# A tree of experts in an audio tower: deep paths as products with subsets of three turns, differences in the weights, and a written merge order

## The chip, the cores and the metric

The kernel runs on one core of a Trainium2 chip. The metric is the time of one execution on the device in microseconds, median of several runs. TensorE (PE) multiplies matrices, VectorE (DVE) and ScalarE (ACT) do elementwise work, SyncE (SP) issues transfers. Each engine takes its own instructions strictly in the order of its program; semaphores make it wait for others.

## The reference

32 sequences of 256 steps with 64 features go through a tokenizer (a convolution with stride 2) and four layers, each of an attention and a feed-forward part. What matters here is the feed-forward part of the third layer, a tree of 255 nodes in levels 0 to 7 with 64x64 weights `w2s`. A token starts at node 0; at each node the sign of its score x·w1s[node] says whether it goes to the left child (2n+1) or the right one (2n+2). The output is

```
out = x + sum over the 8 nodes n on the token's path of
          gelu(score[n]) * (x @ w2s[n] + b2s[n])
```

All other parts (two mixtures of experts, three attentions, and a product-key memory at the end) are as in the kernel before.

## The kernel before

The tokens are split into 8 groups of 4 sequences (512 tokens). Everything up to the fourth attention runs in a loop over groups: `group(nc, front, back)` emits the front of group g+1 (tokens, attention, mixture, attention, mixture, attention: `FRONT`) together with the back of group g (`layer2_tree` and `layer3_attention`: `BACK`). Ahead of the loop the first front runs alone, after it the last back. Then comes the product-key memory, which the change doesn't touch.

Every layer has a program for PE, ACT and DVE, a Python generator. Each `yield` gives a due time, and the instructions up to the next `yield` are a step. `in_order` merges the steps of front and back by these due times, the back's stretched by `STRETCH = 1.2`. The merged order is the order of the engine's program.

The tree works on paths. `m.path` holds blocks of 512 tokens in fp16, one for each node of a level, where a token that isn't on that path is zero. For one level, `m.turn[:, d]` is 1 where the token turns right. A step of `grow` on DVE makes the right children of up to four paths (`RUN`) as products with the turn (line 1287) and the left children as what is left, path minus right child (line 1284). PE multiplies each path with the weights of its node and sums a level in one PSUM bank (line 1081). Weights are there twice, as an fp16 high part and a low part, and the token too, so that one matmul of 128 rows does both. Of the last levels the kernel works by quarters: level 5's children for four paths, then only the right turns of the last level (`last`), where the leaf's weights for the right side were replaced at loading by the difference between right and left leaf, so that the left child needn't be made.

A level's end is a chain: ACT copies the sum of the level (line 1235), PE folds high and low with `m.halves` (line 1148, into bank 4), ACT multiplies by the level's gate (line 1245), PE adds it to bank 3 (line 1154). At the very end DVE adds bank 3 to the back's stream (line 1324).

`load_weights` brings the tree's weights in 16 pieces of 16 nodes into 8 buffers, half on SP's queue and half on ACT's. ACT makes the high part (line 959), DVE the low part (line 988); for the second half of the pieces DVE first makes the differences (line 986) and ACT waits for them.

In the front the steps that come up are the token product (line 325), the residual additions that end the layers (line 357 for the tokens, 443, 614, 694, 614 again and 911), the mixture's hidden steps (493), spreads of expert weights (500), weightings (611) and outputs (505), and in the last attention scores (782), maxima (877), exponentials (838) and mixes (794), eight turns of them.

Of the kernel before, what the change touches and what calls it, by code (L numbers as in the profile page):

```python
# [15 lines left out]

# [14 lines left out]
T = T_IN // 2  # L31
# [10 lines left out]
QUARTERS = 8  # L42
QUARTER = 2 ** (TREE_DEPTH - 2) // QUARTERS
WPIECE = 4 * QUARTER
# [51 lines left out]
def lay_out(inp):  # L96
# [63 lines left out]
    last = 2 ** (TREE_DEPTH - 1)  # L160
    order = [node(level, j) for level in range(TREE_DEPTH) for j in range(2 ** level)] + [NODES]
    for q in range(QUARTERS):
        for leaf in (0, last):
            for side in (0, last // 2):
                order += [node(TREE_DEPTH, q * QUARTER + j + side + leaf) for j in range(QUARTER)]
# [750 lines left out]
def load_weights(nc, m, pack, wide, tree_w2):  # L916
# [6 lines left out]
    loaded, wide_loaded, cleared, high, low, ready = (m.sem("weights_" + x) for x in (  # L923
        "packed", "wide", "constants", "high", "low", "differences"))
    columns = sum(split_columns().values())
    stage_wide = m.shared[:, 0:columns]
    buffers = 8
# [8 lines left out]
    with nc.Block() as block:  # L936
# [12 lines left out]
        def _(a):  # L949
# [13 lines left out]
        def _(v):  # L963
            v.memset(m.front_stream.nT[F:FB, :], 1.0)
# [29 lines left out]
def growth():  # L994

    steps = []
    for level in range(TREE_DEPTH - 2):
# [3 lines left out]
    for q in range(QUARTERS):  # L1006
        for side in ("right", "left"):
            for at in range(q * QUARTER, (q + 1) * QUARTER, RUN):
                steps.append((side, TREE_DEPTH - 2, at, RUN))
            for at in range(q * QUARTER, (q + 1) * QUARTER, RUN):  # L1010
                steps.append(("last", side, at, RUN))
    return steps


def layer2_tree(nc, m, g):
# [16 lines left out]
    made, level_done, last_used, level_copied, folded, level_gated, added, own = (m.sem("l2t_" + x) for x in (  # L1032
        "paths", "level_products", "leaves_used", "products_copied", "levels_folded", "levels_gated", "levels_added", "dve"))
# [4 lines left out]
    bank = (6, 7, 5, 6, 7, 5, 6, 7)  # L1038
    levels = TREE_DEPTH + 1
    steps = growth()  # L1040
    sides = 2 ** (TREE_DEPTH - 2)
    chunks_of_last = [x for x in steps if x[0] == "last"]
# [7 lines left out]
    done = [17.5, 24.5] + [2.5 + max(due[x] for x in steps if x[1] == d - 1 and x[0] == "left") + 0.1 * 2 ** d for d in range(2, 6)]  # L1050
    done += [grown + 1.5, grown + 2.5]
    turns_at = [16 + 1.2 * d for d in range(TREE_DEPTH)]

    def places(kind, level, at, n):

        if kind == "last":
            parents = (at, at + n) if level == "left" else (sides + at % (2 * QUARTER), sides + at % (2 * QUARTER) + n)
            first = sides + 2 * QUARTER + chunks_of_last.index((kind, level, at, n)) % 3 * RUN
            return slice(first, first + n), slice(*parents)
        if kind == "left":  # L1060
            return slice(at, at + n), slice(at, at + n)
        first = at + 2 ** level if level < TREE_DEPTH - 2 else sides + at % (2 * QUARTER)
        return slice(first, first + n), slice(at, at + n)

    def count(kind, level, at):

        return 1 + next(i for i, x in enumerate(steps) if x[0] == kind and x[1] == level and x[2] <= at < x[2] + x[3])

    def tensor(pe):
# [13 lines left out]
        def level(d):  # L1083

            half = 2 ** d // 2
            for j in range(2 ** d):
                if d and (j % RUN == 0 or j == half):
                    made_by = count("left", d - 1, j) if j < half else count("right", d - 1, j - half)
                    yield max(due[steps[made_by - 1]] + 1.4, done[d] - 1.5 - 0.2 * (2 ** d - j))
                    if j == 0 and d >= 3:  # L1090
                        pe.wait_ge(level_copied, d - 2)
# [5 lines left out]
        def quarter(q, side):  # L1097

            d = TREE_DEPTH - 1
            first, final = q == 0 and side == "right", q == QUARTERS - 1 and side == "left"  # L1100
            for j in range(QUARTER):
                at = q * QUARTER + j
                if j % RUN == 0:
                    yield due[side, d - 1, at, RUN] + 1.4
                    if first and j == 0:
                        pe.wait_ge(level_copied, 5)
                    pe.wait_ge(made, count(side, d - 1, at))
                place = 2 ** d - 1 + at + (sides if side == "right" else 0)
                path = at if side == "left" else sides + at % (2 * QUARTER)
                ins = node(d, place, path, first and j == 0, final and j == QUARTER - 1)  # L1110
            if final:
                ins.then_inc(level_done, 1)


# [5 lines left out]
            for j in range(QUARTER):  # L1120
# [6 lines left out]
                if j % RUN == RUN - 1:  # L1127
                    ins.then_inc(last_used, 1)
# [1144 lines left out]
```

## Time and profile before

| | |
|---|---|
| median of 3 runs | 4626.07 us (4624.74 to 4629.13) |
| profiled execution, its own time | 4625.2 us |
| its span | 4623.4 us, 54635 instructions |
| PE busy | 4115.9 us (89%) |
| DVE busy | 3260.1 us (71%) |
| ACT busy | 2172.1 us (47%) |
| mean granted PE clock | 0.917 |

Busy times are of the whole span, of which the product-key memory takes more than half; the tree and the merged loop lie in the first 1900 us. PE's busy time counts a matmul from its start to its end, and matmuls overlap. The granted clock is a share of 2.4 GHz; 0.5 is the lower of its two levels, 1.2 GHz.

### The profile page before, as it was taken

To read this page: it belongs to the slowest core of one execution; us is meant where nothing else is said; L and a number is where in the kernel's file an instruction comes from. 1 tells how busy PE (TensorE), PEld (TensorE's weight loads), DVE (VectorE), ACT (ScalarE), POOL (GpSimd) and SP (SyncE) were. 2 spreads that over 40 slices of the span, in tenths; PEclk is the share of its full clock that TensorE was granted. 3 is DMA by queue.
4 is the path that set the end of the run, shared out by engine and by line. 5 is a ranking of instruction groups with operands and counts; after the bars stand their busy time and mean duration, and the time that the engine had idled before them with its cause. 6 is when DMAs were issued, how large, how long until landed. Compare 5 with 4: busy or idle time off the path is not lost. (4 is left out here: it accounts for less than half of the span.)

```text
span 4623.4 us, 54635 instructions
## 1 busy us (share of the span) xinstructions
PE 4115.9 (89%) x18144; PEld 2261.7 (49%) x18144; DVE 3260.1 (71%) x8891; ACT 2172.1 (47%) x3711; POOL 128.1 (3%) x268
## 2 busy tenths in 40 slices
PE   2687979797979798489999999999999999999998
PEld 1445545555554545245555455555455555455554
DVE  4375757575666666467777777777778777777786
ACT  2233333333343332145555555555555555555555
POOL 0000000000000000000000000000000000000000
PEclk9888779696878788689999999999999999999999
DMA  4000000000000000010000000000000000000000
GB/s 111 6 1 7 1 7 1 7 1 7 1 7 1 7 1 6 8 38 5 4 23 4 4 23 5 4 23 5 4 23 5 4 23 4 23 5 5 23 4 11
DMA packets 24623, 51.78 MB, mean 11 GB/s; under 512 B 11136, under 2 KB 19584, under 8 KB 22912
## 3 DMA queue, kind: packets, MB, share of 16 engines
q1 hardware_dynamic: 23680, 45.87, 3.2%
q8 instruction: 163, 2.67, 0.2%
q10 hardware_dynamic: 640, 2.10, 0.2%
q14 instruction: 140, 1.15, 0.1%
HBM read 46.91 MB, written 1.05 MB: 10 GB/s over the span
## 5 line engine op out<-in xcount | busy, mean ns | idle before, releaser
L1632 PE MATMUL ps<-wts,table 128*128 128x512 f32 x4096 | 1929.8, 594 | 0.0
L1706 ACT ACTIVATE exps<-ps,shift 128x1024 f32<-128x1024 f32 x1024 | 1139.0, 1113 | 1086.6 <-PE ps L1618 1086.6
L1751 DVE SCALAR_TENSOR_TENSOR wts<-ps,exps 128x1024 f32<-128x1024 f32 x1024 | 1254.1, 1225 | 544.3 <-issue 176.2
L1632 PEld LDWEIGHTS ps<-wts,table 128*128 128x128 f32 x4096 | 781.2, 191 | 643.7 <-issue 497.8
L1618 PE MATMUL ps<-mixes,sel 128*128 128x512 f16 x2048 | 616.0, 383 | 27.1 <-issue 14.4
L1081 PE MATMUL ps<-path,tree_w 128*128 128x512 f16 x2040 | 503.5, 393 | 19.3 <-ACT path L1223 8.8
L1618 PEld LDWEIGHTS ps<-mixes,sel 128*128 128x128 f16 x2048 | 185.7, 100 | 354.5 <-issue 312.4
L1081 PEld LDWEIGHTS ps<-path,tree_w 128*128 128x128 f16 x2040 | 196.7, 102 | 264.6 <-DVE path L1287 34.4
L1287 DVE TENSOR_TENSOR path<-path,turn 128x2048 f16<-128x2048 f16 (+2 forms) x264 | 307.7, 1182 | 4.8 <-DVE path L1284 0.2
L611 DVE TENSOR_TENSOR room<-room,ps 128x512 f32<-128x512 f32 x96 | 66.0, 687 | 190.6 <-PE ps L500 190.6
L1284 DVE TENSOR_TENSOR path<-path 128x2048 f16<-128x2048 f16 (+2 forms) x136 | 153.2, 1142 | 42.0 <-PE ps L1081 41.2
L1728 POOL COPY x<-input_all 128x512 f16<-128x512 f16 x66 | 40.2, 609 | 3962.0 <-POOLq L2244 1961.4
L505 PE MATMUL ps<-packed,room 128*128 128x64 f32 x768 | 133.2, 333 | 0.0
L505 PEld LDWEIGHTS ps<-packed,room 128*128 128x128 f32 x768 | 121.1, 241 | 24.2 <-issue 23.2
L1691 ACT COPY mixes<-ps 128x1024 f16<-128x1024 f16 x130 | 130.4, 1003 | 3.7 <-PE ps L1594 3.7
L838 ACT ACTIVATE room<-ps,l2max 128x128 f32<-128x128 f32 x256 | 90.2, 368 | 83.9 <-DVE l2max L878 83.9
L280 ACT ACTIVATE front_std<-front_var 128x4 f32<-128x4 f32 x56 | 11.5, 206 | 233.2 <-DVE front_var L267 233.1
L877 DVE TENSOR_REDUCE l2max<-ps 128x4 f32<-128x512 f32 x64 | 44.1, 689 | 106.4 <-PE ps L782 106.4
L1235 ACT ACTIVATE product<-ps 128x512 f32<-128x512 f32 x64 | 37.5, 600 | 167.4 <-PE ps L1081 167.4
L1594 PEld LDWEIGHTS ps<-ident,split 128*128 128x128 f16 x1040 | 69.4, 98 | 85.0 <-issue 73.0
L561 ACT ACTIVATE room<-ps,packed 128x512 f32<-128x512 f32 x96 | 66.4, 692 | 82.0 <-PE ps L493 82.0
L1767 DVE MATCH_REPLACE8 rest<-top,sc 128x64 f32<-128x64 f32 x528 | 104.4, 209 | 0.0
(274 smaller groups left out, 5038.6 us busy)
## 6 DMA issues: line engine op xcount, KB each, us to landing
table<-table_dram SPq DMA_DIRECT2D x9, 2048.0 KB, 7.7
front<-head_dram SPq DMA_DIRECT2D x66, 128.0 KB, 2.1
path<-tree_w_dram SPq DMA_DIRECT2D x24, 256.0 KB, 12.2
room<-win_dram SPq DMA_DIRECT2D x9, 640.0 KB, 3.9
path<-tree_w_dram ACTq DMA_DIRECT2D x8, 256.0 KB, 18.4
path<-wide_dram SPq DMA_DIRECT2D x1, 1920.0 KB, 9.6
packed<-pack_dram SPq DMA_DIRECT2D x1, 1774.0 KB, 16.6
wo<-head_dram SPq DMA_DIRECT2D x64, 16.0 KB, 2.0
```

The lines of the kernel that those rows point to most:

```text
L505: last = pe.matmul(m.ps[:, 2, b * F:(b + 1) * F], act[:, u, b * T:(b + 1) * T], w2[:, u * F:(u + 1) * F], start=False, stop=u == units - 1 ...
L838: a.activation(pr[:, r, b, k, :], m.ps[:, score_bank(i), c * T:(c + 1) * T], ACT.Exp, bias=m.l2max[:, pair, 4 * r + c:4 * r + c + 1], scal ...
L1081: return pe.matmul(m.ps[:, bank[d], :], m.tree_w[:, place, :], m.path[:, path, :], start=first, stop=last)
L1284: ins = v.tensor_tensor(m.path[:, out, :], m.path[:, parents, :], m.path[:, rights, :], ALU.subtract)
L1287: ins = v.tensor_tensor(m.path[:, out, :], m.path[:, parents, :], spread(m.turn[:, turn, :], 1, n), ALU.mult)
L1594: last = pe.transpose(out[:, (i * GS + b) * T:(i * GS + b + 1) * T], m.split16[:, 2 * pair + i, b, :], m.ident16[:])
L1618: ins = pe.matmul(m.ps[:, c % 4, :], m.sel[:, e * 128:(e + 1) * 128], m.mixes[:, u % 2, c // SELECTORS, :], start=True, stop=True)
L1632: pe.matmul(m.ps[:, 4 + u % 2, :], m.table[:, table, c * 128:(c + 1) * 128], m.wts[:, (u * CHUNKS + c) % RING, :], start=c == 0, stop=c == ...
L1691: a.copy(m.mixes[:, q, 2 * pair:2 * pair + 2, :].rearrange("p i t -> p (i t)"), m.ps[:, 6, :].bitcast(F16)).then_inc(s["mixes"], 1)
L1706: a.activation(m.exps[:, at, :].rearrange("p k t -> p (k t)"), m.ps[:, at, :].rearrange("p k t -> p (k t)"), ACT.Exp, bias=m.shift[:, 0:1] ...
L1751: v.scalar_tensor_tensor(flat(m.wts[:, at, :]), flat(m.ps[:, sums, :]), 0.0, flat(m.exps[:, sums, :]), ALU.is_ge, ALU.mult).then_inc(s["we ...
L1767: last = v.match_replace(out=m.rest[:, i, :], in_to_replace=m.top[:, i, 0:8], in_values=self.scores_by_half(q)[:, i, :], imm_value=LOWEST)
```

## The change

Levels 0 to 3 are grown as before, which gives the 16 paths of level 4 (`BASE = 4`). Deeper paths are no longer made for each node. For each run of four base paths, seven blocks are made: the products of these paths with every subset of the three turns 4, 5 and 6. A path of level 5 to 7 is an alternating sum of such products, and the signs are moved into the weights: at loading, the weights of a level are replaced by differences, right minus left, once for every turn below level 4. So all nodes of the deep levels are still one matmul each. The products go into a ring of 8 blocks of four paths (`CHUNK_RING`); the semaphore `used` says that PE is done with a block. The weights come in 8 pieces of 32 nodes in 4 buffers, and every piece but the first gets one to three differences. The fold of a level goes into the level's own PSUM bank, and the levels' banks are dealt out over four instead of three. The merge of front and back follows a string for each engine, `f` for a step of the front and `b` for one of the back.

```
+BASE = TREE_DEPTH - 3
+RUNS = 2 ** BASE // RUN
+SUBSETS = ((4,), (4, 5), (4, 5, 6), (4, 6), (5,), (5, 6), (6,))
+CHUNK_RING = 8
+WPIECE = 32
...
-    buffers = 8
+    buffers = 4
...
-                if i < pieces // 2:
-                    a.wait_ge(piece_loaded[i % buffers], 32 * (i // buffers + 1))
+                if i == 0:
+                    a.wait_ge(piece_loaded[0], 32)
                 else:
-                    a.wait_ge(ready, i - pieces // 2 + 1)
+                    a.wait_ge(ready, i)
...
-                if i >= pieces // 2:
+                if i:
+
                     v.wait_ge(piece_loaded[i % buffers], 32 * (i // buffers + 1))
-                    left, right = stage[:, i % buffers, 0:WPIECE // 2], stage[:, i % buffers, WPIECE // 2:WPIECE]
-                    v.tensor_tensor(right, right, left, ALU.subtract).then_inc(ready, 1)
+                    turns = i.bit_length()
+                    for turn in range(turns):
+                        inner = RUN * 2 ** (turns - 1 - turn)
+                        by = stage[:, i % buffers].rearrange("p (a k n) f -> p a k (n f)", k=2, n=inner)
+                        ins = v.tensor_tensor(by[:, :, 1], by[:, :, 1], by[:, :, 0], ALU.subtract)
+                        if turn < turns - 1:
+                            link(ins)
+                    ins.then_inc(ready, 1)
...
+    return steps + [("times", subset, q, RUN) for q in range(RUNS) for subset in SUBSETS]
...
-    bank = (6, 7, 5, 6, 7, 5, 6, 7)
+    bank = (6, 7, 5, 4, 6, 7, 5, 4)
...
+        def chunk(q, subset, first):
+
+            for d in range(BASE + 1, TREE_DEPTH + 1):
+                if subset and subset[-1] >= d:
+                    continue
+                turns = range(BASE, d)
+                place = 2 ** d + (q * 2 ** (d - BASE) + sum((t in subset) << d - 1 - t for t in turns)) * RUN
+                last = q == RUNS - 1 and subset == (d - 1,)
+                if q == 0 and not subset:
+                    pe.wait_ge(level_gated, d - 3)
+                for j in range(RUN):
+                    ins = node(d, place + j, first + j, q == 0 and not subset and j == 0, last and j == RUN - 1)
+                if last and d < TREE_DEPTH:
+                    ins.then_inc(level_done, 1)
+            if subset:
+                ins.then_inc(used, 1)
...
-                    if d:
-                        pe.wait_ge(level_gated, d)
                     for b in range(GS):
-                        last = pe.matmul(m.ps[:, 4, b * F:(b + 1) * F], m.product[:, d % 2, b * T:(b + 1) * T], m.halves[:],
+                        last = pe.matmul(m.ps[:, bank[d], b * F:(b + 1) * F], m.product[:, d % 2, b * T:(b + 1) * T], m.halves[:],
...
+                if kind == "times":
+                    chunk = chunks.index((kind, level, at, n))
+                    if chunk == 0:
+                        v.wait_ge(made, len(steps) - len(chunks))
+                    if chunk == CHUNK_RING - 3:
+                        v.wait_ge(level_done, 4)
+                    if chunk >= CHUNK_RING:
+                        v.wait_ge(used, chunk - CHUNK_RING + 1)
+                    if len(level) > 1:
+                        v.wait_ge(made, count("times", level[:-1], at))
+                        parents = slots("times", level[:-1], at)
+                    else:
+                        parents = slice(at * RUN, (at + 1) * RUN)
+                    v.wait_ge(bit_copied, level[-1] + 1)
+                    ins = v.tensor_tensor(m.path[:, slots(kind, level, at), :], m.path[:, parents, :],
+                                          spread(m.turn[:, level[-1], :], 1, n), ALU.mult)
...
+ORDER = {
+    "tensor":
+        "bbbbbbfbbbbbbbbbbfbfffbbbbfbfbbbbbfbbffbbbbbfbfbffbfbbffbffbfffbbbbfbfbfbbbfbfbbbbbbbfbbfbfbfbfbffbf"
+        "fffffffffffffffffffbbbbfbbbbbfbfffbfffffbfbbffbbbffbbffbbbbbbbbbbbbffbbbffbbbfffbfb",
+    "scalar":
+        "bbbbbbfbbbbbbbffbfbbfbbbfbbfffbbffffffffffffffbbfffffffffbbffbbbffbffbffbbfbbfbbbbfbfbbfbf",
+    "vector":
+        "bbfffbbbbfbbbbfbfbfbfbfbbbbffbbbfffbfbfbfbfbbbbbbbfbfbffbffbfbbbbfbbfbbffbfffbbbbffbfbffffffffffffff"
+        "bbffbffffffbffbbffbbffbbbbffbbbbbbfffbfffbffbf",
+}
...
-STRETCH = 1.2
...
+        streams = {"f": stream(front), "b": stream(back)}
+
+        for which in "fb" + (ORDER[engine] if front and back else "fb" * 1000):
+            for _ in streams[which]:
+                break
+        assert not [rest for rest in streams.values() for _ in rest]
```

## Rows read from the trace of the kernel before

**Rows 1.** Busy time of each engine in stretches (instructions); granted clock, DMA share, GB/s.
```profile
673.40:892.80 219.40, 182.21 (x979) 112.62 (x979) 141.86 (x357) 76.41 (x193) 0.00 (x0) 0.82 0.01 4
...
1836.00:1846.00 10.00, 10.00 (x48) 4.49 (x46) 9.86 (x9) 0.00 (x0) 0.00 (x0) 1.00 0.01 2
...
814.70:824.70 10.00, 10.00 (x43) 7.53 (x43) 2.82 (x5) 1.62 (x3) 0.00 (x0) 0.58 0.01 2
```
**Rows 2.** DVE in order of time, first front alone: start, us, instruction.
```profile
60.95 1.49 DVE L325 TENSOR_TENSOR room<-room,packed 128x1280 f32<-128x1280 f32 x1 [1.20 <-DMA room<-win_dram]
...
232.59 0.42 DVE L911 TENSOR_TENSOR back_h<-front_h,ps 128x256 f32<-128x256 f32 x1 [2.09 <-PE ps L809]
```
**Rows 3.** DVE in order of time, third pass of the loop: layers' ends, mixtures, next start.
```profile
674.69 0.60 DVE L262 BATCH_NORM_STATS2 back_stats<-back_h 128x6 f32<-128x64 f32 x4 [4.66 <-issue]
...
687.94 0.42 DVE L357 SCALAR_TENSOR_TENSOR front_h<-front_n,n 128x256 f32<-128x256 f32 x1
...
708.74 0.42 DVE L443 TENSOR_TENSOR front_h<-front_h,ps 128x256 f32<-128x256 f32 x1 [1.16 <-PE ps L407]
...
750.92 0.41 DVE L614 TENSOR_TENSOR front_h<-front_h,ps 128x256 f32<-128x256 f32 x1
...
773.17 0.86 DVE L694 SCALAR_TENSOR_TENSOR front_h<-ps,front_rstd,front_h 128x64 f32<-128x64 f32 x4 [0.49 <-PE ps L657]
...
804.48 0.69 DVE L611 TENSOR_TENSOR room<-room,ps 128x512 f32<-128x512 f32 x1 [3.31 <-PE ps L500]
...
825.74 0.42 DVE L614 TENSOR_TENSOR front_h<-front_h,ps 128x256 f32<-128x256 f32 x1 [2.65 <-PE ps L505]
...
847.04 0.68 DVE L877 TENSOR_REDUCE l2max<-ps 128x4 f32<-128x512 f32 x1
...
888.29 0.42 DVE L911 TENSOR_TENSOR back_h<-front_h,ps 128x256 f32<-128x256 f32 x1 [3.77 <-PE ps L809]
...
893.43 0.60 DVE L262 BATCH_NORM_STATS2 back_stats<-back_h 128x6 f32<-128x64 f32 x4 [4.72 <-issue]
```
**Rows 4.** All engines in order of time, loading of the weights.
```profile
10.32 3.40 ACT L953 ACTIVATE wide_weights<-path 128x3840 f16<-128x3840 f32 x1 [2.82 <-DMA path<-wide_dram]
13.75 4.16 DVE L967 SCALAR_TENSOR_TENSOR wide_weights<-path,wide_weights 128x3840 f16<-128x3840 f32 x1 [11.83 <-ACT wide_weights L953]
...
23.48 1.06 ACT L959 ACTIVATE tree_w<-path 128x1024 f16<-128x1024 f32 x1 [9.76 <-DMA path<-tree_w_dram]
...
25.15 1.06 ACT L959 ACTIVATE tree_w<-path 128x1024 f16<-128x1024 f32 x1 [0.61 <-DMA path<-tree_w_dram]
...
58.53 1.22 DVE L988 SCALAR_TENSOR_TENSOR tree_w<-path,tree_w 128x1024 f16<-128x1024 f32 x1 [1.12 <-ACT tree_w L959]
```
**Rows 5.** ACT and DVE in order of time, third pass: a table load, two single instructions.
```profile
692.68 1.28 ACT L1216 ACT_TABLE_LOAD   x1
...
693.97 1.06 ACT L1216 ACTIVATE path<-path 128x1024 f32<-128x1024 f32 x1
...
704.69 1.23 DVE L1315 TENSOR_TENSOR path<-path 128x1024 f32<-128x1024 f32 x1
```
**Rows 6.** Costliest groups, the tree on DVE: busy us, mean ns, idle before.
```profile
L1287 DVE TENSOR_TENSOR path<-path,turn 128x2048 f16<-128x2048 f16 (+2 forms) x264 | 307.7, 1182 | 4.8 <-DVE path L1284 0.2
...
L1284 DVE TENSOR_TENSOR path<-path 128x2048 f16<-128x2048 f16 (+2 forms) x136 | 153.2, 1142 | 42.0 <-PE ps L1081 41.2
```
**Rows 7.** PE in order of time, third pass: tree matmuls, spreads of the second mixture.
```profile
748.64 6.21 PE L1081 MATMUL ps<-path,tree_w 128*128 128x512 f16 x28
...
806.24 0.39 PE L500 MATMUL ps<-weightsT,twice 16*128 16x512 f16 x1
...
808.03 0.39 PE L500 MATMUL ps<-weightsT,twice 16*128 16x512 f16 x1
```
**Rows 8.** PE and DVE in order of time: a turn of the last attention.
```profile
872.73 1.15 PE L782 MATMUL ps<-room 32*128 32x128 f32 x8
...
873.92 0.69 DVE L877 TENSOR_REDUCE l2max<-ps 128x4 f32<-128x512 f32 x1 [0.39 <-PE ps L782]
...
875.27 1.06 PE L794 MATMUL ps<-room 128*32 128x128 f32 x8 [0.36 <-DVE room L888]
...
878.56 0.69 DVE L877 TENSOR_REDUCE l2max<-ps 128x4 f32<-128x512 f32 x1 [3.34 <-PE ps L782]
```

More of the change, by code:

```diff
@@ L17 @@
+import itertools
 from contextlib import ExitStack
@@ L158, in node @@
         return at
[L160 to L165, printed above, removed]
+    order = [node(level, j) for level in range(BASE + 1) for j in range(2 ** level)] + [NODES]
+    for level in range(BASE + 1, TREE_DEPTH + 1):
+        turns = [range(2)] * (level - BASE)
+        for q in range(RUNS):
+            for taken in itertools.product(*turns):
+                order += [node(level, q * RUN + j + sum(x << BASE + i for i, x in enumerate(taken))) for j in range(RUN)]
     w2s = np.concatenate([inp["L2_ffn_w2s"], np.zeros((1, F, F), f)], 0)
@@ L1001, in growth @@
     steps = []
-    for level in range(TREE_DEPTH - 2):
+    for level in range(BASE):
         for kind in ("right", "left"):
@@ L1049, in layer2_tree, with slots @@
     grown = at
[L1050 to L1051 removed]
+    done = [17.5, 24.5] + [2.5 + max(due[x] for x in steps if x[1] == d - 1 and x[0] == "left") + 0.1 * 2 ** d
+                           for d in range(2, BASE + 1)]
+    done += [2.5 + due["times", subset, RUNS - 1, RUN] for subset in ((4,), (5,), (6,))]
     turns_at = [16 + 1.2 * d for d in range(TREE_DEPTH)]
[L1054 to L1063, printed above, removed]
+    def slots(kind, level, at):
+        if kind == "times":
+            first = 2 ** BASE + chunks.index((kind, level, at, RUN)) % CHUNK_RING * RUN
+            return slice(first, first + RUN)
+        return at if kind == "left" else at + 2 ** level
     def count(kind, level, at):
[L1067 removed]
+        return 1 + next(i for i, x in enumerate(steps) if x[0] == kind and x[1] == level and
+                        (x[2] == at if kind == "times" else x[2] <= at < x[2] + x[3]))
     def tensor(pe):
@@ L1132, in paths @@
         def paths():
-            for d in range(3, TREE_DEPTH - 1):
+            for d in range(3, BASE + 1):
                 yield from level(d)
-            for q in range(QUARTERS):
-                for side in ("right", "left"):
-                    yield from quarter(q, side)
+            for q in range(RUNS):
+                yield max(due["times", SUBSETS[0], q, RUN], done[BASE] - 1, done[BASE - 1] + 4.6)
+                chunk(q, (), q * RUN)
+                for subset in SUBSETS:
+                    yield due["times", subset, q, RUN] + 1.4
+                    pe.wait_ge(made, count("times", subset, q))
+                    chunk(q, subset, slots("times", subset, q).start)
@@ L1491, in group, with steps, stream @@
 def group(nc, front, back):
-    def steps(eng, part):
-        def stream(layers, stretch):
+    def steps(eng, engine, part):
+        def stream(layers):
             for start, layer in layers:
-                for due in part(layer)(eng):
-                    yield due if due == LAST else (start + due) * stretch
-        for _ in in_order(stream(back, STRETCH), stream(front, 1)):
-            pass
+                yield from part(layer)(eng)
+        streams = {"f": stream(front), "b": stream(back)}
[3 more added lines that the diff above has]
+        assert not [rest for rest in streams.values() for _ in rest]
     with nc.Block() as block:
```

98 lines of the change are left out of this document (23 added, 75 removed).

## The prediction

> **What bounds the kernel now.** I read the windows first, then VectorE's timeline layer by layer. In one pass of the merged loop, front of group g+1 with back of group g, PE is busy 182 of 219 us, DVE 142, ACT 76, and PE is granted 0.82 of its clock [rows 1]: no engine is full. The front alone runs its six layers in 172.1 us (60.95 to 233.01) [rows 2]; in the loop, with the back between, its layers from the first attention on end at 709.16, 751.33, 774.03, 826.16 and 888.71, and the next pass begins at 893.43, 218.7 us after 674.69 [rows 3]. A pass is the front's chain, lengthened by what of the back stands ahead of it in the in-order queues. The last tree, without a front, runs PE full, 48 instructions in 10 us [rows 1]. The weights' load ends at 59.75 in a chain of difference, ACT, DVE, next piece [rows 4].
>
> **Weights' load.** 8 pieces of 128x2048 replace 16 of 128x1024, in 4 buffers for 8, with the same bytes. ACT takes 1.06 at 1024 and 3.40 at 3840, the low part on DVE 1.22 and 4.16 [rows 4]: at 2048 that is 1.89 and 2.29. A difference works on half a piece, 1024 values, 1.23 [rows 5]; piece 0 has none, piece 1 one, 2 and 3 two, 4 to 7 three. ACT needs the differences, the low part needs ACT, and DVE takes the next difference only after it: nothing overlaps. Piece 0 lands with twice the bytes, where the second piece does now, about 25.1 (the first ACT instruction is at 23.48, and pieces land some 1.7 apart). Then 4.2, 5.4, twice 6.7 and four times 8.0: the end is at 79.9. **+20.1.** Ends of the range: 22.8 if ACT and low part simply double, 17 if chained differences overlap and piece 0 lands at 23.5. Later pieces are asked for when their buffer is free, 18 us and more before the chain needs them.
>
> **DVE's tree work.** 50 instructions a tree become 38: 33 products stay 33, 17 differences become 5. The means are 1182 and 1142 ns [rows 6], and the 12 that go are of the full form, four of level 4 and eight of level 5: 12 x 1.2 = 14.4 us a tree. TensorE keeps 255 tree matmuls: 31 down to level 4, then four runs of 12 + 12 + 8 + 4 + 4 + 8 + 4 + 4 = 56. Since DVE idles 77 us of a pass, the 14.4 are worth between nothing and 14.4 a pass; the order decides. So I follow the order strings step by step, with t = 0 at 674.69 and durations of this trace.
>
> *Tokens and first attention.* On DVE the back's scale now stands before the front's first product: moments, root and scale to 2.7, token product, sum and moments (5.9) to 8.6, the back's low, compare and two bits (3.1) to 11.7, variance 12.5, four bits 15.05. The token root on ACT comes behind the gelu and two table loads: 11.6 + 1.28 + 1.06 + 1.28 + 0.2 = 15.4. Scale, last bit, activation: 19.7, where it ended at 13.7 (688.36 [rows 3]). The attention I take at 20.6, near the 20.8 it has now, because gate transposes and bias products cross ahead of its mixing: end at 40.3 for 34.5. **5.8 later.**
>
> *First mixture.* Normalization, turn, router, exp and first gelu, with 16 matmuls of level 4 and an addition, bring PE to the second hidden step at 53.0. From there PE's queue sets the end: 40 tree matmuls at 0.216 (28 in 6.21 less the last one's drain [rows 7]) 8.6, three hidden steps and the weights' turn 2.2, spreads, outputs, one fold and one addition 8.2. End at 72.4 for 76.6.
>
> *Attention of layer 1.* 28 tree matmuls, 6.05 us, stand ahead of its transposes, which could start at 76 and start at 78. 40 more lie in the gaps where it waits for ACT and DVE. It ends at 92.2 for 99.3.
>
> *Second mixture.* 52 matmuls, 11.2 us, hold its turn until 102.2, its input being ready at 99.4; 12 stand between logits and first hidden step. First weighting at 118.8 for 129.8. Now the stretch from there to the layer's end takes 21.7 us, 804.48 to 826.16 [rows 3], with folds, gates and additions of the tree between its units and the clock at 0.58 [rows 1]. In the new order no back step stands there: a unit with a hidden step repeats in 1.79 [rows 7], one without in some 1.35, and eight units with their ends take 12.6. End at 131.4 for 151.5.
>
> *Attention of layer 2.* It places the last 20 tree matmuls and the last sums; 18.3 to its first scores, 18.6 now. Its turns cost 1.15 + 0.1 + 0.69 + 0.66 + 1.06 = 3.7 when nothing intervenes, 4.6 as shown [rows 8]; from the first maximum to the end is now 41.7 [rows 3]. In the new order most queries stand where PE waits for maximum and scale, but one gap holds twelve steps of the back's attention, some 6 us. I get 35.4 from first maximum to end, at 186.3.
>
> The loop's edge stays 4.7: 191.0 a pass. For half-clock stretches and waits that the walk leaves out I add 4: 195, **23.7 less a pass**, 166 in seven. Ends: 3.3 less, if only the second mixture's stretch gains its 9.1 and the start loses 5.8; 35 less, if those 4 don't come and all eight turns run at 3.7.
>
> ScalarE's table loads: the new order has 14 a pass for 12. A load takes 1.28 and its function starts right at its end, 692.68 to 693.97 [rows 5]. The Trainium skill (ScalarE: Activation LUTs, What ACT_TABLE_LOAD costs) puts a drain of some 1380 ns beside it, 2.66 us a switch; this trace shows no such drain. By the row the two loads ahead of the token root make the scale wait 0.4; by the page it is 2.8 more a pass, 20 in all, and the time an estimated 4495.
>
> *First front alone:* unchanged. *Last tree alone:* PE is full, so DVE's 14.4 are worth nothing but around level 4, whose four differences no longer stand ahead of the deep levels: -4 (0 to -14).
>
> The profiled execution took 4625.2 (span 4623.4 and 1.8 around it), 0.9 under the median 4626.07. 4625.2 + 20.1 - 166 - 4 = **4475**.
>
> **Rivals.** *The ring holds the front (slower).* With eight chunks in the ring DVE waits for PE, and the front's DVE steps queue behind. The tightest place: the third run's (4, 5, 6) chunk waits until the second run's (4, 5) is used, at 84.0, and is made at 85.2, where the maximum behind it is wanted at 85.1. From 72 to 131 PE runs 164 tree matmuls; each at half clock costs 0.216 more, and DVE and front wait for them. If all run so, the pass is 195 + 35 = 230, the run 4625 + 20 + 79 - 4 = 4720. For it: the clock falls in busy stretches too (0.58 beside a full PE [rows 1]). Against: PE is denser here than now. It decides from about 100 such matmuls on, as the pass has to gain over 2.3 to pay the load.
> *The front runs free.* Front alone 172.1 and 6 for edge and entry are 178: 41 less a pass, 4625 + 20 - 287 - 4 = 4354. Against: 28 and 52 tree matmuls ahead of its transposes, and the start 5.8 later.
> *DVE's work alone counts:* were DVE the bound, 14.4 less a tree, eight trees, and the load: 4625 + 20 - 115 = 4530. Against: DVE's idle 77 us.
> *The change doesn't do what it says:* the matmul count could rise; 255 is counted above, so this is excluded.
>
> **Numbers.** The forecast's kind (a pass gains 14 to 32; 4417 to 4543) 0.66; the front nearly free (below 4417) 0.08; half the gain, DVE's rival in it (to 4610) 0.13; next to nothing (to 4635) 0.05; ring or clock take it all (over 4635) 0.08. Time 4475, range 4410 to 4610. A measurement tells 0.2% (9 us) from no change: faster 0.87, same 0.05, slower 0.08.
>
> **What would show it.** Load's end near 80; 304 DVE instructions that make paths for 400; passes near 195; first attention's end near t = 40, second mixture's weightings ended within 13 us of the first one's start. A pass of 215 or more with DVE waiting for PE ahead of products is the ring; passes right and the load at 60 make the time 20 too high. What makes me wrong first is the stretch from 72 to 131, which holds most of the gain.

## The result, and the profile after

The changed kernel takes 4443.56 us, median of 4 runs (4434.03 to 4451.12), against 4625.4 of the kernel before on the same chip: a ratio of 0.9607 [0.9582, 0.9631], faster by 3.9%. The profiled execution took 4449.38 (span 4447.6, mean granted clock 0.936 for 0.917). Its difference lies in these stretches; a pass goes from its first instruction on VectorE to that of the next pass.

| | before | after | difference | predicted |
|---|---|---|---|---|
| weights' load and first front (start of the first pass) | 234.62 | 261.04 | +26.4 | +20.1 |
| seven passes | 1529.83 | 1334.92 | -194.9 (27.8 each) | -166 (23.7 each) |
| last back, to its addition to `h_all` | 129.06 | 120.72 | -8.3 | -4 |
| the rest | | | +1.0 | 0 |
| sum, profiled execution | 4625.2 | 4449.4 | -175.8 | -150 |

Three passes of the changed kernel: stretch, its length, then each engine's busy time (instructions), granted clock, DMA share, GB/s. VectorE has 346 instructions for 357 and 129 us for 142 [rows 1]; TensorE has the same 979.

```profile
261.04:447.78 186.74, 163.54 (x979) 103.52 (x979) 128.84 (x345) 80.16 (x196) 0.00 (x0) 0.89 0.01 5
447.78:639.18 191.40, 168.56 (x979) 106.86 (x979) 128.87 (x346) 79.00 (x195) 0.00 (x0) 0.87 0.02 5
639.18:834.12 194.94, 171.85 (x979) 109.93 (x979) 128.87 (x346) 78.99 (x195) 0.00 (x0) 0.85 0.01 4
```

The work is the same in the three and the lengths are not; what goes with the lengths is the granted clock (0.89, 0.87, 0.85), to which the experiments come back. Clock and gaps also share the gain. Between the third pass before [rows 1] and the second pass here, the time in which TensorE does nothing falls from 37.2 to 22.8 us, and the same 979 matmuls take 168.56 us for 182.21 at a granted clock of 0.87 for 0.82. VectorE in order of time, second pass (start, duration, instruction), the lines that answer to [rows 3]:

```profile
447.78 0.60 DVE L265 BATCH_NORM_STATS2 back_stats<-back_h 128x6 f32<-128x64 f32 x4 [5.03 <-issue]
...
467.20 0.42 DVE L360 SCALAR_TENSOR_TENSOR front_h<-front_n,n 128x256 f32<-128x256 f32 x1
...
483.89 0.42 DVE L446 TENSOR_TENSOR front_h<-front_h,ps 128x256 f32<-128x256 f32 x1 [1.07 <-PE ps L410]
...
512.93 0.42 DVE L617 TENSOR_TENSOR front_h<-front_h,ps 128x256 f32<-128x256 f32 x1
...
531.92 0.85 DVE L697 SCALAR_TENSOR_TENSOR front_h<-ps,front_rstd,front_h 128x64 f32<-128x64 f32 x4
...
558.27 0.69 DVE L614 TENSOR_TENSOR room<-room,ps 128x512 f32<-128x512 f32 x1 [7.18 <-PE ps L503]
...
564.58 0.69 DVE L614 TENSOR_TENSOR room<-room,ps 128x512 f32<-128x512 f32 x1 [0.66 <-PE ps L503]
565.93 0.69 DVE L614 TENSOR_TENSOR room<-room,ps 128x512 f32<-128x512 f32 x1 [0.67 <-PE ps L503]
567.95 0.69 DVE L614 TENSOR_TENSOR room<-room,ps 128x512 f32<-128x512 f32 x1 [1.33 <-PE ps L503]
570.38 0.69 DVE L614 TENSOR_TENSOR room<-room,ps 128x512 f32<-128x512 f32 x1 [1.74 <-PE ps L503]
573.99 0.42 DVE L617 TENSOR_TENSOR front_h<-front_h,ps 128x256 f32<-128x256 f32 x1 [2.92 <-PE ps L508]
...
593.49 0.69 DVE L880 TENSOR_REDUCE l2max<-ps 128x4 f32<-128x512 f32 x1
...
612.73 0.68 DVE L880 TENSOR_REDUCE l2max<-ps 128x4 f32<-128x512 f32 x1
621.61 0.69 DVE L880 TENSOR_REDUCE l2max<-ps 128x4 f32<-128x512 f32 x1 [0.39 <-PE ps L785]
...
634.08 0.42 DVE L914 TENSOR_TENSOR back_h<-front_h,ps 128x256 f32<-128x256 f32 x1
639.18 0.61 DVE L265 BATCH_NORM_STATS2 back_stats<-back_h 128x6 f32<-128x64 f32 x4 [4.68 <-issue]
```

Counted from the pass's start, the front's layers end at 19.8, 36.5, 65.6, 85.0, 126.6 and 186.7. Held against the forecast's steps:

| | forecast | measured |
|---|---|---|
| tokens end | 19.7 | 19.8 |
| first attention ends | 40.3 | 36.5 |
| first mixture ends | 72.4 | 65.6 |
| attention of layer 1 ends | 92.2 | 85.0 |
| second mixture, first weighting | 118.8 | 110.5 |
| second mixture ends | 131.4 | 126.6 |
| last attention, first maximum | 151 | 145.7 |
| last attention ends | 186.3 | 186.7 |

The blocks of tree matmuls that the forecast put ahead of the two transpositions are there, in TensorE's order of time (the interval is the same pass; between them 40 more matmuls in the gaps):

```profile
512.73 6.21 PE L1078 MATMUL ps<-path,tree_w 128*128 128x512 f16 x28
518.77 0.60 PE L288 MATMUL ps<-packed,front_n 128*64 128x128 f32 x4
...
531.49 11.39 PE L1078 MATMUL ps<-path,tree_w 128*128 128x512 f16 x52
542.81 1.09 PE L296 MATMUL ps<-packed,n 128*64 128x128 f32 x16
```

### The profile page after: what moved, and what is told of

It is laid out like the page before. It is cut to its first block and busy times, and to the rows that moved or that the text cites. A ratio compares the mean times of both kernels' runs of the same rounds, so it can differ in the third digit from the quotient of the medians.

```text
span 4447.6 us, 54233 instructions
## 1 busy us (share of the span) xinstructions
PE 4012.9 (90%) x18144; PEld 2224.1 (50%) x18144; DVE 3169.0 (71%) x8796; ACT 2189.7 (49%) x3717; POOL 127.7 (3%) x268
## 5 line engine op out<-in xcount | busy, mean ns | idle before, releaser
L1078 PE MATMUL ps<-path,tree_w 128*128 128x512 f16 x2040 | 484.4, 387 | 17.9 <-DVE path L1263 16.8
L1257 DVE TENSOR_TENSOR path<-path,turn 128x2048 f16<-128x2048 f16 x224 | 267.8, 1222 | 44.0 <-PE ps L1078 40.2
L1725 POOL COPY x<-input_all 128x512 f16<-128x512 f16 x66 | 40.3, 611 | 3785.4 <-PE ps L1569 1793.8
L1711 ACT ACTIVATE probs<-msk,amax 128x128 f32<-128x128 f32 x260 | 102.6, 399 | 1.3 <-DVE amax L1860 1.3
L1577 PEld LDWEIGHTS ps<-front,queries 64*128 64x128 f32 x528 | 65.2, 191 | 51.7 <-issue 48.5
## 6 DMA issues: line engine op xcount, KB each, us to landing
path<-tree_w_dram ACTq DMA_DIRECT2D x4, 512.0 KB, 19.7
```

The costliest lines, as they stand in the source:

```text
L1078: return pe.matmul(m.ps[:, bank[d], :], m.tree_w[:, place, :], m.path[:, path, :], start=first, stop=last)
L1257: ins = v.tensor_tensor(m.path[:, slots(kind, level, at), :], m.path[:, parents, :], spread(m.turn[:, level[-1], :], 1, n), ALU.mult)
L1711: a.activation(m.probs3[:, at], m.msk[:, at], ACT.Exp, bias=m.amax[:, b:b + 1], scale=F ** -0.5, accum_out=m.asum[:, b:b + 1]).then_inc(s[ ...
```

## The experiments

**The planner's merge with the new tree.** Only the order goes back: front and back are merged by due times with a stretch, as before, at 1.25 and at 1.15.

```
+STRETCH = 1.25
...
-        def stream(layers):
+        def stream(layers, stretch):
             for start, layer in layers:
-                yield from part(layer)(eng)
...
-        for which in "fb" + (ORDER[engine] if front and back else "fb" * 1000):
-            for _ in streams[which]:
-                break
...
+                for due in part(layer)(eng):
+                    yield due if due == LAST else (start + due) * stretch
+        for _ in in_order(stream(back, STRETCH), stream(front, 1)):
+            pass
```

> The changed tree and loading, but front and back merged by due times as in the kernel before, the back's due times stretched by 1.25 instead of 1.2. Theory that the order makes the gain: passes are back near 218 us, the time near 4444 + 7 x 27 = 4634. Rival, that the tree's smaller work on DVE makes it: passes stay within a few us of 190.7, the time 4440 to 4470. Half and half (14.4 us of DVE a pass are worth their size): passes near 204, time near 4538.

> As the run with 1.25, with a stretch of 1.15, to see how much one such figure moves the time. Order theory: within 40 us of the run with 1.25, and near 4634. Rival: 4440 to 4470 for both.

Measured: 4688.06, ratio 1.015 [1.013, 1.0169], and 4694.54, ratio 1.0162 [1.0143, 1.0182]. The passes take 227.0 and 226.7 on average (261.65 to 1850.68 and 260.43 to 1847.3, seven each). So the new tree under the planner is slower than the kernel before (218.6 a pass), and the written order is worth 36 us a pass (227.0 for 190.7), more than the whole gain of 27.8 and more than the order theory had. That is against this planner, with the due times of the new steps and the starts of the layers as they stand in the kernel; a planner with due times fitted to the new tree wasn't tried. TensorE alone in the third pass with 1.25 (stretch, length, busy time, clock, DMA share, GB/s):

```profile
720.63:949.29 228.66, 190.68 (x979) 0.78 0.01 4
```

Held against the second pass of the changed kernel, 15 us of the difference are gaps (38.0 for 22.8) and 22 us the same matmuls taking longer, 190.68 for 168.56. So more than half of what the order is worth here comes with the granted clock, 0.78 for 0.87; why the clock is lower in the planner's order isn't shown. The second mixture of the same pass:

```profile
858.25 0.69 DVE L614 TENSOR_TENSOR room<-room,ps 128x512 f32<-128x512 f32 x1 [6.72 <-PE ps L503]
...
880.03 0.42 DVE L617 TENSOR_TENSOR front_h<-front_h,ps 128x256 f32<-128x256 f32 x1 [2.92 <-PE ps L508]
```

The first weighting comes 137.6 us into the pass, not 110.5: under the planner the tree is over at 130.9, ahead of it, and with the written order at 138.1, behind the whole second mixture. From the first weighting to the end it takes 22.2 us, 21.7 before [rows 3], and 16.1 with the written order. Here it isn't the back that stands in the way: all 84 matmuls of the stretch are the mixture's own, and they run at the half clock from end to end (all engines, as for the passes above; the changed kernel's stretch has 0.75):

```profile
858.25:880.45 22.20, 21.74 (x84) 15.42 (x81) 5.91 (x9) 3.44 (x5) 0.00 (x0) 0.50 0.00 1
```

The order on the old tree wasn't tried: its strings name the steps of the new one.

**Twelve more products.** Each tree gets back, on VectorE alone, as many products of the full form as the change takes away, into a block that nothing reads.

```
+                    if level in ((4, 5), (4, 6), (5, 6)):
+                        v.tensor_tensor(m.spare[:], m.path[:, parents, :],
+                                        spread(m.turn[:, level[-1], :], 1, n), ALU.mult)
...
```

> The changed kernel with 12 more products a tree on DVE (each of 128x2048 fp16, 1.22 us, written to a block that nobody reads), so that DVE has as many tree instructions as before, in the new order. Order theory: DVE idles some 60 us of a pass, the 14.6 us cost 0 to 4 a pass, the time is 4444 to 4475. Rival, that DVE's smaller work counts: 14.6 x 8 = 117 more, 4560.

Measured: 4500.72 (4484.87 to 4527.64), ratio 0.9764 [0.9727, 0.9801], between the two theories. The medians differ by 57 us, some 8 a pass; the profiled run is the shortest of the four. In it a pass takes 196.0 on average, 5.3 more for 14.6 us of work, and the last tree, from the start of its back to that of its addition to the stream, takes 94.3 for 94.2 (1631.27 to 1725.58, 1595.96 to 1690.15): there twelve products cost 0.1. How both come about is to be seen in TensorE's busy time, from 50 to 115 us into a pass and in 20 us in the middle of the last tree (in the first fence of each kernel TensorE alone: stretch, length, busy time, clock, DMA share, GB/s; in the second all engines, as above). First the changed kernel:

```profile
497.78:562.78 65.00, 64.77 (x363) 1.00 0.00 1
```

```profile
1655.96:1675.96 20.00, 20.00 (x95) 9.08 (x93) 13.70 (x12) 0.00 (x0) 0.00 (x0) 1.00 0.00 1
```

And the kernel with the twelve products:

```profile
701.33:766.33 65.00, 61.97 (x332) 0.97 0.00 1
```

```profile
1691.27:1711.27 20.00, 20.00 (x94) 9.10 (x93) 19.46 (x18) 0.00 (x0) 0.00 (x0) 1.00 0.00 1
```

In this part of the last tree VectorE fills up (19.46 of 20) and TensorE has no gap in either kernel: TensorE is the bound there. In the pass TensorE has no gap in the changed kernel; the products put 3 us of gaps there, and the clock falls in that stretch too, which it does in no pass of the changed kernel. So VectorE's work is hidden, with little to spare: a pass lies between the two theories, 5.3 with the clock in it and 3.4 (194.6 for 191.2) where the half clock behind 50 us sums to the same (25.7 for 25.5 us).

**The ring.** Seven blocks, with the slots of eight and the wait for level 4 at the same product; and nine, where that wait comes one product later.

```
-CHUNK_RING = 8
+CHUNK_RING = 7
+FIRST_IN_TREE = 5
...
-                    if chunk == CHUNK_RING - 3:
+                    if chunk == FIRST_IN_TREE:
...
-            paths = 2 ** BASE + CHUNK_RING * RUN
+            paths = 2 ** BASE + 8 * RUN
```

```
-CHUNK_RING = 8
+CHUNK_RING = 9
```

> Ring of seven blocks instead of eight, nothing else. If the ring has no slack, DVE and the front's maxima behind it come 1 to 3 us later at several places of a pass: 2 to 6 us a pass, the time 4458 to 4486. Rival: what the ring holds is hidden behind PE, which is full there: within 5 us of 4444.

> The ring of computed chunks holds nine chunks in place of eight (52 slots of paths in place of 48). With seven chunks a pass took 10.6 us longer. Theory A, the ring binds in its own right: the products' waits for the matmuls that still read a chunk (40.2 us over the whole execution at eight chunks) fall to under 15, and a pass becomes 2 to 5 us shorter, 15 to 40 us in all. Theory B, at eight chunks the written order and VectorE's own work bind and the ring's last wait only stands where VectorE would otherwise be idle: within 1 us a pass, under 8 us in all.

Measured: seven 4522.22, ratio 0.9794 [0.9771, 0.9817], passes of 201.3; nine 4464.22 (4447.13 to 4489.23), ratio 0.9663 [0.9639, 0.9687], passes of 196.1. The products' group in the list of costliest groups (busy, mean ns, idle before and what ended it), with eight, seven and nine blocks:

```profile
L1257 DVE TENSOR_TENSOR path<-path,turn 128x2048 f16<-128x2048 f16 x224 | 267.8, 1222 | 44.0 <-PE ps L1078 40.2
```

```profile
L1258 DVE TENSOR_TENSOR path<-path,turn 128x2048 f16<-128x2048 f16 x224 | 269.6, 1223 | 132.0 <-PE ps L1079 129.3
```

```profile
L1257 DVE TENSOR_TENSOR path<-path,turn 128x2048 f16<-128x2048 f16 x224 | 267.2, 1221 | 21.7 <-PE ps L1078 17.7
```

Seven blocks triple the wait for TensorE, and TensorE then lacks paths: 3 to 4 us of gaps between 50 and 112 us into a pass, 0.2 with eight. The 10.6 us a pass, more than either theory had, are not the ring's wait alone: five of the seven passes also have the half clock 28 to 50 us into the pass (9 to 22 us), and the two without it take 197.8 and 197.7, 6.6 more than the 191.2 of eight blocks, with 3.7 us of half clock between 50 and 112 in it. Nine halve the wait, and no pass becomes shorter. The ring rival was therefore real, one block away, but at eight it doesn't bind. That nine comes out slower than eight goes with the clock, as the next part shows; whether the ring has a part in when the clock falls isn't shown.

**Four lengths of one pass.** I took the granted clock of all passes in parts, in the changed kernel, in the run with nine blocks and in the three with another load (next part), and turned it into time at the half clock (2 x (1 - granted clock) x length). Without each run's last pass, which is 2.8 shorter, there are 30 passes, and 29 have one of four lengths (the other, 198.4, has 22.0, 6.7 and 3.0):

| half clock 28 to 50 us into the pass | 112 to 140 | 140 to 8 us before the next pass | length |
|---|---|---|---|
| 0 | 6.7 | 3.1 | 186.5 to 186.7 (2 passes) |
| 0 | 10.1 | 10.4 | 191.0 to 191.4 (16) |
| 17.2 | 6.7 | 3.7 | 194.7 to 194.9 (4) |
| 17.2 | 6.7 | 10.0 | 197.8 to 198.1 (7) |

The third pass of the changed kernel and the first with nine blocks are a matched pair, 194.94 and 194.74 (TensorE alone, 28 to 50 us and 115 to 165 us into the pass):

```profile
667.18:689.18 22.00, 22.00 (x110) 0.61 0.00 1
...
754.18:804.18 50.00, 45.79 (x277) 0.90 0.00 1
```

```profile
290.61:312.61 22.00, 22.00 (x110) 0.61 0.00 1
...
377.61:427.61 50.00, 45.79 (x277) 0.90 0.00 1
```

With equal clock, eight and nine blocks agree within 0.2 us. The same pass with eight blocks but another clock, the second of the changed kernel:

```profile
475.78:497.78 22.00, 22.00 (x152) 1.00 0.01 1
...
562.78:612.78 50.00, 45.30 (x242) 0.80 0.00 1
```

In the third pass the clock rises some 26 us into the pass, falls to the half at 29.5 and rises again at 46.6; in the second it rises at 26 and stays up. In both TensorE is recorded busy without a gap from 26 to 50 us. What decides which of the four a pass becomes stays open: the work is the same. All seven passes of the run with nine blocks have the stretch at 28 us, one of seven in the changed kernel, two of seven with nine blocks and another load. Runs of one kernel differ by 17 us with the changed kernel and 42 with nine blocks, the longer ones at the lower mean clock, so the smaller edits are read by stage.

**The load.** First VectorE makes the differences of piece n+1 before the low part of piece n; then also the tree's pieces are transferred right behind the wide weights, the packed constants and the window behind the fourth piece, and VectorE uses the packed constants behind the last piece. The third kernel is the second with nine blocks.

```
             for i in range(pieces):
...
+                if i + 1 < pieces:
+                    differences(i + 1)
                 v.wait_ge(high, i + 2)
```

```
-            sp.dma_start(m.packed[:], pack).then_inc(loaded, 16)
-            sp.dma_start(m.window.rearrange("p b k -> p (b k)"), m.dram["win"][0]).then_inc(m.window_loaded, 16)
             for i in range(pieces):
+                if i == buffers:
+                    sp.dma_start(m.packed[:], pack).then_inc(loaded, 16)
+                    sp.dma_start(m.window.rearrange("p b k -> p (b k)"), m.dram["win"][0]).then_inc(m.window_loaded, 16)
...
```

> In the load VectorE makes the differences of tree piece n+1 before the low part of piece n, so that ScalarE's high part of n+1 can run beside the low part of n. Theory A, the load's chain is differences, high part, low part of one piece after the other, in turn on two engines (54.6 us behind the first piece): the overlap takes out about 1.9 us for each of the pieces behind the first, and the first pass starts near 249, 12 us earlier than 261.04. Theory B, the chain waits for the transfers of the pieces: VectorE now waits for each piece to land, and the start moves by less than 4 us. The passes stay at 190.7 in both.

> Beside the edit of the differences ahead, the tree's pieces are transferred right behind the wide weights; the packed constants and the window follow the fourth piece, and VectorE uses the packed constants after the last piece. Theory A, the first piece landed 6 us later than forecast because the packed constants and the window shared the 16 DMA engines with it: the load ends near 63 (62 to 67) in place of 85.9, the first pass starts near 239, and the kernel is some 22 us faster than the changed one. Theory B, the transfers are bound by their sum and the constants used last cost what the first piece gains: no more than the 12 us that the differences ahead bring.

> Ring of nine chunks and the load of the tree's pieces first, together, the version that should beat both kernels if either does. The two edits touch different stretches (the first front and the passes), so the gains add: by theory A of both, 35 to 60 us faster than the changed kernel, near 4390; by theory B of both, within 12 us of it. If the sum falls short by over 8 us, the edits share a cause.

Measured: 4450.63 (4436.72 to 4455.4), ratio 0.9637 [0.9619, 0.9655]; 4448.19, ratio 0.9626 [0.9606, 0.9646]; 4443.19, ratio 0.9613 [0.959, 0.9635]: none is told from the changed kernel by its total. By stage the first pass starts at 248.22, 239.35 and 240.46 in place of 261.04, gains of 12.8, 21.7 and 20.6, as theory A has it both times. ScalarE and VectorE in order of time, first the changed kernel:

```profile
31.25 1.91 ACT L962 ACTIVATE tree_w<-path 128x2048 f16<-128x2048 f32 x1 [15.23 <-DMA path<-tree_w_dram]
...
83.59 2.29 DVE L999 SCALAR_TENSOR_TENSOR tree_w<-path,tree_w 128x2048 f16<-128x2048 f32 x1 [1.98 <-ACT tree_w L962]
87.07 1.49 DVE L328 TENSOR_TENSOR room<-room,packed 128x1280 f32<-128x1280 f32 x1 [1.18 <-DMA room<-win_dram]
```

With the differences ahead:

```profile
31.86 1.91 ACT L962 ACTIVATE tree_w<-path 128x2048 f16<-128x2048 f32 x1 [15.60 <-DMA path<-tree_w_dram]
...
68.13 4.48 DVE L1001 SCALAR_TENSOR_TENSOR tree_w<-path,tree_w 128x2048 f16<-128x2048 f32 x2
```

With the tree's pieces first as well:

```profile
16.17 1.91 ACT L963 ACTIVATE tree_w<-path 128x2048 f16<-128x2048 f32 x1 [0.37 <-DMA path<-tree_w_dram]
...
38.62 3.75 DVE L980 TENSOR_TENSOR path<-path 128x1024 f32<-128x1024 f32 x3 [5.17 <-DMA path<-tree_w_dram]
```

Without the packed constants and the window ahead of it the first piece is there 15 us earlier; they come back in as a wait of 5.2 of VectorE for the fifth piece. The totals agree with the stages: differences ahead, the profiled run has passes of 190.71 on average, the changed kernel 190.70, and a span 12.7 shorter (4434.9 for 4447.6). With the pieces first, five of seven passes have the further stretch, 194.5 on average, and the passes give back 26.9 (1361.8 for 1334.9).

**Filling TensorE's waits at the start of a pass.** Matmuls that nothing reads, in a bank that is free there, 29 and 53 of them; the third kernel is the first with the differences ahead.

```
+        def fill(n):
+            for _ in range(n):
+                pe.matmul(m.ps[:, 1, :], m.ident16[:], m.tree_w[:, 0:4, :].rearrange("p n f -> p (n f)"),
+                          start=True, stop=True)
...
+        fill(FILL[0])
         yield 5
         norm.pe_turn(pe)
+        fill(FILL[1])
...
```

> Twenty-nine matmuls that nothing reads are put where TensorE waits at the start of a pass (14 ahead of the first transposition of the tree's norm, 1, 4, 6 and 4 in the four waits behind it). In the changed kernel a pass has the half clock for 30.7 us from its start, two stretches of 10.2 us in its middle, and now and then a further 17.1 us just behind the first; passes take 191.1 without the further stretch, 194.9 to 198 with it, 186.7 where the half clock sums to 37.5. Theory A, the waits at the start bring the half clock, and the half clock is on the path from about 20 us into the pass: the first stretch falls under 20 us, the further one does not come, a pass takes 184 to 188, the kernel is 25 to 50 us faster than the changed one. Theory B, at the start the path is VectorE's and ScalarE's and the clock there costs nothing, or the fill does not raise it: passes within 1.5 us of 191. The fill in the way would show as passes over 193 with unchanged half-clock stretches.

> The same fill with 53 matmuls (24, 2, 7, 12 and 8), so that at the full clock too they cover most of each wait. Theory A: if 29 leave gaps in which the clock stays down, 53 raise it and a pass takes 182 to 187. Theory B, the clock doesn't answer to the fill: each matmul at half clock takes 0.43 us, the additional 24 take 10 us, of which the part that no wait covers delays the tree's start: passes 2 to 6 us longer than with 29.

> The fill of 29 together with VectorE making the load's differences one piece ahead (first pass starts 12.8 us earlier), the version that should beat both kernels: by theory A of both 38 to 62 us faster than the changed kernel, near 4395; if the fill does nothing, 12 us faster within what the passes' clock stretches scatter (4430 to 4455).

Measured: 4452.87 (4446.13 to 4458.69), ratio 0.9633 [0.9619, 0.9648]; 4512.09, ratio 0.9753 [0.9731, 0.9775]; 4434.24 (4429.59 to 4445.67), ratio 0.9596 [0.9581, 0.9612]. The first pass with 29 (TensorE alone: whole pass, then from 6 us before to 28 us into it), and the same second stretch of the changed kernel:

```profile
261.44:447.87 186.43, 169.12 (x1008) 0.93 0.02 5
255.44:289.44 34.00, 24.54 (x123) 0.79 0.00 1
```

```profile
255.04:289.04 34.00, 18.95 (x94) 0.59 0.00 1
```

The fill does raise the clock at the start (half clock 27.9 us to 14.3), and the pass is 0.3 shorter; the second passes, with equal clock further on, are 191.40 and 192.16. Theory B holds: at the start TensorE waits for 15 of the 34 us in the changed kernel, and its clock costs next to nothing. The fill delays the tokens' end by 0.9 (20.3 for 19.4 to the start of the last instruction, second pass), so no more than about 1 us can be the clock's. With 53 it becomes worse in a way that neither theory had. In five of seven passes the clock is down from 28 to 50 us into the pass, TensorE busy throughout (fourth pass):

```profile
878.02:900.02 22.00, 22.00 (x79) 0.50 0.00 1
```

In these 22 us 79 matmuls get done, 152 at the full clock (the row from 475.78 above). Two passes without fill have the same 22 us (the 198.4 above and the last with seven blocks), so that the fill brings them is likely, not shown. The last kernel has the lowest median of all, but its ratio isn't told from the changed kernel's; what is shown of it is its load (first pass at 247.56, 13.5 earlier).

## Why the prediction was right, and where it was not

Forecast 4475 (4410 to 4610), chance of faster 0.87; measured 4443.56. The direction holds, and so does the main mechanism: the written order makes the gain, as the tree's steps stand ahead of the front only where 28 and 52 matmuls do. The gain doesn't lie quite where the forecast had it: the first mixture gains 13.1 us (forecast 10.0), the second 10.5 (13.0). For the second mixture's stretch the reason given, no back step between its units, is not enough: it gains 5.5 for the 9.1 forecast, and under the planner, with no back step in it either, it takes 22.2 at the half clock. The forecast timed the written order with durations of the kernel before, and had no term for a clock that rises with the order. Of the signs it named, 304 VectorE instructions make paths (224 in the row of line 1257 above and 80 of the upper levels), and the second mixture's weightings end 12.8 us after the first one's start. The size is short by 26 us in the profiled execution (4449.4), from these terms:

**The load, +20.1, was +26.4.** The chain after the first landing took 54.6 (31.25 to 85.88) where the forecast had 54.8 (25.1 to 79.9): costing it instruction by instruction was right (the terms as printed sum to 55.0). The landing of piece 0 was wrong, 31.25 for 25.1. It was taken "where the second piece does now" [rows 4]; with pieces twice as large everything behind the first request lands later. In the list of DMA issues (KB each, median us from issue to landing) the wide weights took 9.6 before, the packed constants 16.6:

```profile
path<-wide_dram SPq DMA_DIRECT2D x1, 1920.0 KB, 11.9
packed<-pack_dram SPq DMA_DIRECT2D x1, 1774.0 KB, 21.9
```

The 16 DMA engines are full in both kernels from 5 to 25 us, and move 263 GB/s from 10 to 15 us where they moved 326. Why they move less isn't settled; that the piece waits behind the other transfers is shown by the run with the pieces first, 16.17.

**The 4 us added a pass for half-clock stretches** were not there as such: passes take 190.7 on average, and the walk without them gave 191.0. Seven passes gave 29 more than forecast. But that the walk came out right is luck in part, as it has errors of both signs. First attention: 20.6 expected, 16.7 measured, with TensorE at the full clock from 475 on in the second pass, 7 us into the attention. First mixture: 32.1 expected (its printed terms sum to 31.7), 29.0 measured. By then the front is 7 us early, and it stays so up to the second mixture. That mixture's stretch was to take 12.6; the intervals between weightings that the forecast used, 1.79 and 1.35, are there up to 565.93, and then become 2.0 and 2.4, because the clock falls at 566:

```profile
559.00:566.00 7.00, 7.00 (x45) 4.65 (x43) 2.82 (x5) 3.35 (x4) 0.00 (x0) 1.00 0.00 0
566.00:577.00 11.00, 11.00 (x43) 8.16 (x44) 4.60 (x18) 0.20 (x1) 0.00 (x0) 0.53 0.01 1
```

(Columns as for the passes above.) It takes 16.1 here and 13.8 in the first pass, where less of it is at half clock. Last attention: 35.4 expected from first maximum to end, 41.0 measured, hardly less than the 41.7 before [rows 3]. The turn with twelve steps of the back's attention takes 8.9 from maximum to maximum (612.73 to 621.61); the forecast put the gap at some 6 and doesn't say whether the turn's own 3.7 is in it. Some 3 us are the clock, as the third pass, with 3.7 us at half clock after 140 in place of 10.4, takes 37.9; what makes the other 2.5 isn't settled. So half-clock stretches were a real cost, placed in the wrong part: at the start they cost next to nothing, further on they make passes differ by up to 11, and what balanced them were the two layers costed too high.

**The last tree, -4, was -8.3**, inside its range of 0 to -14, but not for the reason given. The kernel before had gaps in TensorE's work (17.1 and 18.4 busy of 20 in the second and third 20 us of its last back, 18.9 and 20.0 after). They aren't waits for the differences of level 4: in the list of TensorE's waits in the last back (total us, times, longest) the fold of a level waits for ScalarE's gate of the level before, which still has to read the bank that all folds shared:

```profile
PE ps L1148 <- ACT gated L1245: 4.0, 4, 1.6
```

The changed kernel folds into each level's own bank and has none of these waits. That is half of the 8.3; the other half, 4.3, is TensorE's busy time over the last back, 104.3 for 108.7, with less of it at the half clock.

**The rivals.** DVE's work alone is out: twelve products more cost about a third of their time in a pass, clock included, and 0.1 us in the last tree; and under the planner the products taken away gained nothing. The ring doesn't bind at eight blocks and costs 6.6 us a pass at seven, 10.6 with the further stretches at half clock. The front doesn't run free: the 28 and 52 matmuls hold it, and from 28 to 115 us into a pass TensorE has 0.2 us of gaps. That is what I didn't say: the front's chain still sets the start and the end of a pass, but in between the bound is now TensorE itself.

**Table loads.** The two ahead of the token root go as the row of before had it [rows 5], 1.28 and the function at once (changed kernel, third pass):

```profile
653.18 1.28 ACT L370 ACT_TABLE_LOAD   x1
...
654.48 0.20 ACT L370 ACTIVATE front_std<-front_var 128x4 f32<-128x4 f32 x1
```

By the drain that the Trainium skill adds (ScalarE: Activation LUTs, What ACT_TABLE_LOAD costs) the time would have been an estimated 4495; the trace shows none, and tokens end at 19.8 as forecast without it.

## What to carry to other kernels

Where two streams share in-order queues, the order can be worth more than the operations saved: here 36 us a pass against a merge by due times not fitted to it, under which the new tree lost 8. Part of such a gain can come with the clock: compare the gaps of the busiest engine and its busy time for the same work, each by itself. Look for the stretch in which an engine has no gap; work taken from another engine there is worth little, and work added there is paid where the cover ends (here 3.4 to 5.3 of 14.6 us a pass, 0.1 in the last tree). When a total scatters by more than an edit is worth, compare the stage that the edit touches, and pair passes of equal granted clock.

## What the runs showed of the hardware

Identical passes of one run (the tree's pieces first) take 186.5, 191.4, 194.8 or 197.9 us, by where the granted clock falls to half; a fall at 28 us into the pass (17.2 us at 1.2 GHz) costs 8.2 (186.74 to 194.94), with TensorE recorded busy for all of the 22 us around it. The Trainium skill (TensorE: Matmul & The Clock Gate, HAM oscillation — how this bites in real kernels) counts a stretch at the lower clock as half its length lost; for this stretch, an estimated 8.6 by that rule, the trace agrees with its 8.2. At the start of the pass it does not: 13.6 us of half clock less would be an estimated 6.8 by the rule, and the pass is 0.3 shorter; TensorE waits there for 15 of 34 us, as seen above. Filling TensorE's waits with 53 matmuls was followed by a longer stretch at half clock (over 22 us) in work that ran at the full clock in 20 of the 35 passes of the five runs taken in parts.
